# Layer 3 of a four-layer graph network: the order of the weighted sums, of the row factors and of two tiles

## The chip, the cores and the metric

The kernel runs on the 8 cores of one Trainium2 chip. Each core computes one of 8 graphs (batch elements) by itself, with the weights and the adjacency matrix shared; no core talks to another. The metric is the device time of the slowest core in microseconds. TensorE is called PE here, VectorE DVE, ScalarE ACT, GpSimd POOL.

## The reference

The network has four attention layers over 1024 nodes of 128 features, each with a layer norm in front and a residual behind. The change touches the fourth (layer 3), which has 8 heads of 16 features:

```
x_proj = einsum('bnd,hdf->bhnf', x, W)
e = leaky_relu(e_src[..., :, None] + e_dst[..., None, :], 0.2)
e = e + (softplus(beta_tilde) * log(adj + 1e-6))[:, None, :, :]
e = where(adj > 0, e, neg_inf)
attn = softmax(e, axis=-1)
h = einsum('bhij,bhjf->bhif', attn, x_proj)
return h @ W_out.T        # added to x
```

The kernel writes the exponential of the leaky relu as a product. With a factor r of the row i, and c and d of the column j, a weight is max(r, c) * edge * d. DVE computes max(r, c) * edge in one instruction; ACT and POOL compute it as relu(r - c) + c (two passes of ACT) and then times edge (POOL); d is already in the values v3.

## The kernel before, in words

Layer 3 works on tiles of 128 columns j (partitions) by 1024 rows i, one for each head and block of columns: 8 heads by 8 blocks, 64 tiles. A chunk n is four tiles, those of heads 4g to 4g+3 for block c, with g = n // 8 and c = n % 8; tile (n, k) is that of head 4g+k. There are 16 chunks. Chunks 0 to 7 make the sums of heads 0 to 3, chunks 8 to 15 those of heads 4 to 7.

The prologue (on DVE from line 1697 to 1730, on ACT from 1190 to 1207, on PE to 925) makes the maxima, shifts the row terms in two halves (`shift(0)`, `shift(1)`, line 1694), takes their exponential into tB (line 1202), subtracts the maximum from the column terms (dm3), takes c3 and d3 from it, and scales the values by d3 into v3 (line 1729).

A row factor (line 929) spreads the row of one head over 128 partitions: PE multiplies it out of tB into a PSUM slot, in two halves. PSUM has three slots and the accumulators `acc`. DVE reads the factor straight from slot k for its tiles (line 1756). For the tiles begun by ACT, ACT copies the factor to SBUF first (`keep_factors`, line 1210), and those of heads 2 and 6 too, since they are read longer than slot 2 holds them. Factors 3 and 7 go through `acc`, which is the accumulator of the sums as well, so the sums can begin only when both are copied.

`VECTOR_ORDER` is the order in which DVE makes its 44 tiles, `POOL_ORDER` that of the 20 tiles that ACT begins (lines 1226, 1227) and POOL ends (line 537). `SHARED` names the chunks with two tiles for POOL. DVE's tiles go to a ring of 12 buffers, POOL's to one of 8. A tile's buffer comes free when PE has done the chunk of its former tile (`pv3_done`).

All orders are written out by hand; each engine takes its instructions in order and waits for semaphores.

## Time and profile before

| what | us |
|---|---|
| median of 3 runs (slowest core) | 288.68 (286.85 to 290.17) |
| the profiled execution, its own time | 288.15 |
| its span on the slowest core (core 5) | 286.3 |
| spans of the 8 cores | 282.5 to 286.3 |
| layer 3's first DVE tile, start | 220.04 |
| layer 3's last DVE tile, start and duration | 274.48, 1.28 |

The busy shares name each engine with its busy time, its share of the span and its number of instructions. A row of the timeline is start, duration in microseconds, engine, line, operation, output and input with their shapes, and how many instructions it merges; in brackets stands how long the engine had idled and what released it. A row of the chain of waits has start, duration, engine, output, line and count. A row of the stretches has the stretch, its length, busy time of PE, of PE's weight loads, of DVE, ACT and POOL with the number of instructions in brackets, the granted share of PE's full clock of 2.4 GHz (0.50 is 1.2 GHz), the share of the DMA engines and GB/s. Neighbouring instructions of one engine overlap at their ends.

### The profile page before, as it was taken

The page shows a single profiled execution, that of the slowest core. Times are in us where ns is not written, and L with a number is a line of the kernel's source. Part 1 is how long each engine was busy: PE and PEld are TensorE (multiplying, and loading weights), DVE is VectorE, ACT ScalarE, POOL GpSimd, SP SyncE. Part 2 cuts the span into 40 slices and gives each one's busy share as a digit, 9 for nine tenths or more (in the row PEclk, how much of TensorE's full clock was granted, in tenths as well). Part 3 has the DMA queues.
Part 4 walks back from the last instruction along what each step waited for, and adds up shares of the span by engine and source line. Part 5 has one row for each costly group of instructions (what it writes and reads, how often), then busy time and mean ns, then how long its engine had stood idle before and what let it go on. Part 6 is the DMA issues. An engine that isn't in the chain of part 4 may idle for free.

```text
span 286.3 us, 5289 instructions; the slowest of 8 cores (282.5 to 286.3 us)
## 1 busy us (share of the span) xinstructions
PE 253.0 (88%) x2011; PEld 136.7 (48%) x2011; DVE 237.5 (83%) x437; ACT 206.8 (72%) x294; POOL 186.1 (65%) x138
## 2 busy tenths in 40 slices
PE   3979889999997989879999999999997398789885
PEld 3542222223224678846767777777764122122224
DVE  3475989888998798687997999999858999999953
ACT  1354847887776798955899899887644999789921
POOL 7127175797746610139999999999620689977950
PEclk9997979999999999999999999999999669697999
DMA  4999000000000020002440000000000000000001
GB/s 120 209 326 322 25 0 2 1 0 2 0 3 1 0 76 0 2 0 78 143 149 1 2 2 2 0 2 2 3 1 0 0 2 0 0 2 0 0 2 73
DMA packets 3912, 11.15 MB, mean 39 GB/s; under 512 B 688, under 2 KB 944, under 8 KB 3888
## 3 DMA queue, kind: packets, MB, share of 16 engines
q1 hardware_dynamic: 3600, 10.16, 11.5%
q10 hardware_dynamic: 288, 0.66, 1.1%
q8 instruction: 16, 0.26, 0.4%
q14 instruction: 8, 0.07, 0.1%
HBM read 10.29 MB, written 0.52 MB: 38 GB/s over the span
## 4 chain that ended last, share of the span: by engine, by line
PE 46%; DVE 11%; ACT 6%; issue 2%; POOL 0%; DVEq 0%; ACTq 0%; POOLq 0%
PE psum L551 11%; PE acc L975 8%; PE acc L824 6%; PE psum L802 6%; DVE ring L1756 3%; PE psum L787 3%; PE acc L968 2%; DVE tiles L1756 1%; ACT edge L1104 1%; ACT edge L1098 1%; PE psum L929 1%; PE acc L847 1%; DVE ring L1605 1%; DVE hT L1756 1%; ACT tiles L1226 1%
## 5 line engine op out<-in xcount | busy, mean ns | idle before, releaser
L537 POOL TENSOR_TENSOR tiles<-tiles,edge 128x1024 f32<-128x1024 f32 x20 | 46.9, 2379 | 16.9 <-ACT tiles L1227 16.9
L1068 ACT ACTIVATE ring<-psum 128x1024 f32<-128x1024 f32 x32 | 31.1, 1021 | 18.6 <-PE psum L668 18.6
L1605 DVE CUSTOM_DVE_ANT_0 ring<-psum,maskB 128x1024 f32<-128x1024 f32 x32 | 39.0, 1217 | 0.0
L1153 ACT ACTIVATE ring<-ring,small 128x1024 f32<-128x1024 f32 x32 | 36.6, 1145 | 0.2 <-DVE small L1605 0.2
L478 POOL TENSOR_TENSOR xs<-xs,tC 128x512 f32<-128x512 f32 x13 | 20.8, 1599 | 22.4 <-DVE tC L1412 22.4
L975 PE MATMUL acc<-tiles,v 128*32 128x512 f32 x128 | 33.5, 671 | 1.2 <-POOL tiles L537 1.2
L551 PE MATMUL psum<-ident,ring 128*128 128x128 f32 x256 | 33.6, 274 | 0.0
L551 PEld LDWEIGHTS psum<-ident,ring 128*128 128x128 f32 x256 | 29.4, 140 | 5.5 <-issue 1.9
L1756 DVE SCALAR_TENSOR_TENSOR ring<-psum,vn,edge 128x1024 f32<-128x1024 f32 x24 | 29.1, 1278 | 1.6 <-issue 0.6
L498 POOL TENSOR_SCALAR maskB<-v 128x1024 bf16<-128x1024 int32 x8 | 28.9, 3637 | 2.0 <-DVE hn L1310 1.2
L1402 DVE TENSOR_SCALAR ring<-ring 128x1024 f32<-128x1024 f32 x26 | 21.8, 844 | 7.2 <-ACT ring L1068 6.8
L975 PE MATMUL acc<-ring,v 128*32 128x512 f32 x96 | 26.6, 712 | 1.1 <-DVE hT L1756 1.1
L1227 ACT ACTIVATE tiles<-tiles,vn 128x1024 f32<-128x1024 f32 x20 | 23.0, 1149 | 0.7
L409 POOL TENSOR_SCALAR rstd<-mv 128x4 f32<-128x4 f32 (+3 forms) x12 | 2.8, 234 | 31.5 <-DVE mv L1296 24.2
L802 PE MATMUL psum<-stacks 128*128 128x512 f32 x64 | 23.0, 441 | 0.1
L456 POOL TENSOR_SCALAR pair<-maskB 128x512 f32<-128x512 bf16 x6 | 15.0, 2496 | 12.0 <-DVE maskB L1330 11.9
L684 PE MATMUL acc<-ring,ones 128*32 128x512 f32 x128 | 17.9, 633 | 5.1 <-DVE ring L1399 3.1
L824 PE MATMUL acc<-pair,vn 128*32 128x128 f32 x128 | 19.8, 278 | 0.0
L660 PE MATMUL psum<-kq 32*128 32x512 f32 x128 | 19.2, 671 | 0.0
L684 PE MATMUL acc<-ring,vn 128*32 128x512 f32 x128 | 18.0, 637 | 1.1 <-DVE tC L1412 1.1
L1226 ACT ACTIVATE tiles<-pair,vn 128x1024 f32<-128x1024 f32 x16 | 18.2, 1138 | 0.0
L512 POOL TENSOR_TENSOR edge<-edge,mask 128x1024 f32<-128x1024 f32 x8 | 17.0, 2143 | 0.0
(289 smaller groups left out, 676.8 us busy)
## 6 DMA issues: line engine op xcount, KB each, us to landing
edge<-in_adjT SPq DMA_DIRECT2D x8, 512.0 KB, 13.5
v<-in_adj SPq DMA_DIRECT2D x8, 512.0 KB, 3.3
rows<-in_rows ACTq DMA_DIRECT2D x1, 640.0 KB, 9.5
xin<-in_x SPq DMA_DIRECT2D x2, 256.0 KB, 3.4
out<-xs SPq DMA_DIRECT2D x2, 256.0 KB, 2.1
wT<-in_matrices SPq DMA_DIRECT2D x1, 320.0 KB, 15.1
wT<-in_matrices SPq DMA_DIRECT2D x1, 256.0 KB, 5.5
w<-in_L_gnn_W SPq DMA_DIRECT2D x2, 64.0 KB, 14.6
```

Source lines behind the costliest of these rows:

```text
L498: pool.tensor_scalar(maskB[:, c, :], adj_stage[:, c % 2, :].bitcast(I32), 0.0, -BIG, ALU.is_equal, ALU.mult).then_inc(S["maskN_ready"], 1)
L537: pool.tensor_tensor(tile, tile, edge[:, n % T, :], ALU.mult).then_inc(S["p3_pool"], 1)
L551: last = nc.tensor.transpose(dst[:, t * P:(t + 1) * P], src[:, t * P:(t + 1) * P], ident[:])
L684: last = mm(acc[h * DH0:(h + 1) * DH0, k, :], lhs, ring[:, (2 * m + h // 2) % RING, (h % 2) * HALF:(h % 2 + 1) * HALF], start=True, stop=True)
L802: last = mm(slot[1 - w % 2][:, cs], qs[:, h, blk * P:(blk + 1) * P], ks[:, h, cs], start=True, stop=True)
L824: last = mm(ctx2_at(blk)[h * DH0:(h + 1) * DH0], vn[:, c * P + h * DH0:c * P + (h + 1) * DH0], pT[(H0 * blk + h) % PT_RING][:, c * P:(c + ...
L975: last = mm(sums3[32 * h:32 * h + 32, i * HALF:(i + 1) * HALF], v3[:, c, 4 * g + h, :], tile3(n, h)[:, i * HALF:(i + 1) * HALF], start=Fal ...
L1068: go(ring[:, u % RING, :], slot[slot0(u)], ACT.Exp, scale=SCALE).then_inc(S["e0_done"], 1)
L1153: go(ring[:, w % RING, :], ring[:, w % RING, :], ACT.Exp, scale=-1.0, bias=nm2[:, w:w + 1], accum_out=z2[:, w:w + 1]).then_inc(S["p2_ready ...
L1227: go(tile, tile, ACT.Identity, bias=c3[:, c, h:h + 1]).then_inc(S["t3_ready"], 1)
L1605: v.tensor_tensor_reduce(out=ring[:, w % RING, :], in0=slot[1 - w % 2], in1=maskB[:, w // H0, :], scale=-SCALE, scalar=-FLOOR, op0=ALU.add ...
L1756: v.scalar_tensor_tensor(out=tile3(n, k), in0=slot[k], scalar=c3[:, c, h:h + 1], in1=edge[:, c, :], op0=ALU.max, op1=ALU.mult).then_inc(S[ ...
```

## The change

- The constants: chunk 10 and not 9 shares two tiles with POOL (20 tiles as before). The factors are made in the order 2, 3, 0, 1, 7, 4, 6, 5 and copied in the order 3, 2, 7, 6. Two tiles, (0,3) and (1,3), are split.
- A split tile is only relu(r - c) * edge. The missing part, c * edge, is summed by PE from a second product, of the values times c (`v3_scaled`, by ACT) with `edge` itself.
- DVE makes head 2's tiles of chunks 6 and 7 first, then heads 0 and 1; tile (9,2) moves forward.
- PE starts the sums as soon as factor 3 is copied, and sums the eight tiles of chunks 0 and 1 one by one, in the order (0,2), (1,2), (0,0), (0,1), (0,3), (1,0), (1,1), (1,3), each when it is ready. It makes factor 7 in slot 2 after tile (7,2) and before chunk 5; factors 4 and 6 come between chunks 5 and 6, factor 5 between chunks 6 and 7.
- ACT makes the first pass of tile (0,3) straight from `acc` and copies factor 3 after it; it copies factor 7 after tile (7,3), and its c3 and d3 come after both halves of tB.
- DVE's second shift comes right after the first.

```diff
--- before.py
+++ after.py
@@ -61,12 +61,13 @@
 PIECES3 = (range(0, 4), range(4, 7), range(7, 8))
 
 CHUNKS3 = H3 * T // 4
-REFILL = 3
-SHARED = (3, 5, 9, 12)
+SHARED = (3, 5, 10, 12)
+SPLIT3 = ((0, 3), (1, 3))
+SINGLY = 2
 G0_DONE = 13
-FACTORS_SPREAD = (2, 3, 0, 1, 7, 4, 5, 6)
+FACTORS_SPREAD = (2, 3, 0, 1, 7, 4, 6, 5)
 ROW_TILE = 32
-FACTORS_KEPT = (3, 7, 2, 6)
+FACTORS_KEPT = (3, 2, 7, 6)
 
 
 def by_gpsimd(n):
@@ -79,8 +80,8 @@
 POOL_ORDER = [(n, k) for n in range(CHUNKS3) for k in by_gpsimd(n)]
 VECTOR_ORDER = [(0, 2), (1, 2), (0, 0), (0, 1), (1, 0), (1, 1)]
 VECTOR_ORDER += [(n, k) for n in range(2, T - 2) for k in range(4) if k not in by_gpsimd(n)]
-VECTOR_ORDER += [(n, k) for k in range(4) for n in range(T - 2, T) if k not in by_gpsimd(n)]
-VECTOR_ORDER += [(T, 0), (T, 1), (T + 1, 0), (T + 1, 1), (T, 2)]
+VECTOR_ORDER += [(n, k) for k in (2, 0, 1, 3) for n in range(T - 2, T) if k not in by_gpsimd(n)]
+VECTOR_ORDER += [(T, 0), (T, 1), (T + 1, 0), (T + 1, 1), (T, 2), (T + 1, 2)]
 VECTOR_ORDER += [(n, k) for n in range(T + 2, CHUNKS3 - 2) for k in range(4) if k not in by_gpsimd(n)]
 VECTOR_ORDER += [(n, k) for k in range(4) for n in range(CHUNKS3 - 2, CHUNKS3) if k not in by_gpsimd(n)]
 
@@ -141,7 +142,7 @@
     "r3_psum fac3_ready v3_ready "
 
 
-    "p3_ready t3_ready p3_pool pv3_done o3_ready on3_psum on3_read cn3_ready cT3_psum cT3_ready o3_psum x_done")
+    "p3_ready v3c_ready t3_ready p3_pool pv3_done o3_ready on3_psum on3_read cn3_ready cT3_psum cT3_ready o3_psum x_done")
 
 
 class Links:
@@ -225,6 +226,7 @@
         cn3 = hn[:]
         v3 = sb("v3", [P, T, H3, SLOT3])
 
+        v3_scaled = sb("v3_scaled", [P, len(SPLIT3), SLOT3])
         bnst = sb("bnst", [P, T, 6])
         mv = sb("mv", [P, T, 2])
         rstd, minus_half = (sb(n, [P, T]) for n in ("rstd", "minus_half"))
@@ -346,6 +348,10 @@
             if k in by_gpsimd(n):
                 return pool_ring3[POOL_ORDER.index((n, k)) % len(pool_ring3)]
             return ring3[VECTOR_ORDER.index((n, k)) % len(ring3)]
+
+        def v3c(n, k):
+
+            return v3_scaled[:, SPLIT3.index((n, k)), :]
 
 
         sums3 = acc[:].rearrange("p i c -> p (i c)")
@@ -944,40 +950,80 @@
                 row_factors((2, 3), (slots[2], accs))
                 pe.wait_ge(S["v3_ready"], 1)
                 row_factors((0, 1), slots)
-                pe.wait_ge(S["fac3_ready"], 1)
-                row_factors((7,), (accs,))
-                for n in range(CHUNKS3):
+
+                def empty_rows(g):
+
+                    for i in range(NH):
+                        mm(sums3[:, i * HALF:(i + 1) * HALF], sv3[0:1, g * P:(g + 1) * P],
+                           empty_row[:, i * HALF:(i + 1) * HALF], start=True, stop=False)
+
+                def tile_ready(n, k):
+
+                    if k in by_gpsimd(n):
+                        pe.wait_ge(S["p3_pool"], POOL_ORDER.index((n, k)) + 1)
+                    else:
+                        pe.wait_ge(S["p3_ready"], VECTOR_ORDER.index((n, k)) + 1)
+                    if (n, k) in SPLIT3:
+                        pe.wait_ge(S["v3c_ready"], SPLIT3.index((n, k)) + 1)
+
+                def weighted(n, k, i):
+
                     g, c = n // T, n % T
-                    if n == T - REFILL:
-
-                        for k in range(3):
-                            pe.wait_ge(S["p3_ready"], VECTOR_ORDER.index((T - 1, k)) + 1)
-                            row_factors((4 + k,), slots[k:k + 1])
-                    if n == G0_DONE:
-
-                        pe.wait_ge(S["o3_ready"], 1)
-                        pe.wait_ge(S["p3_ready"], VECTOR_ORDER.index((CHUNKS3 - 1, 0)) + 1)
-                        transpose_blocks(sums3_nat[0], tA).then_inc(S["on3_psum"], 1)
-                    if c == 0:
-
-                        if g == 0:
-                            pe.wait_ge(S["fac3_ready"], 2)
-                        else:
-                            pe.wait_ge(S["o3_ready"], 1)
-                        for i in range(NH):
-                            mm(sums3[:, i * HALF:(i + 1) * HALF], sv3[0:1, g * P:(g + 1) * P],
-                               empty_row[:, i * HALF:(i + 1) * HALF], start=True, stop=False)
-
-                    pe.wait_ge(S["p3_ready"], tiles_until(VECTOR_ORDER, n))
-                    pe.wait_ge(S["p3_pool"], tiles_until(POOL_ORDER, n))
+                    rs, cs = slice(32 * k, 32 * k + 32), slice(i * HALF, (i + 1) * HALF)
+                    if (n, k) in SPLIT3:
+                        mm(sums3[rs, cs], v3c(n, k), edge[:, c, cs], start=False, stop=False)
+                    return mm(sums3[rs, cs], v3[:, c, 4 * g + k, :], tile3(n, k)[:, cs],
+                              start=False, stop=(c == T - 1))
+
+                def chunk(n):
+
+                    for k in range(4):
+                        tile_ready(n, k)
                     for i in range(NH):
-                        for h in range(4):
-                            last = mm(sums3[32 * h:32 * h + 32, i * HALF:(i + 1) * HALF], v3[:, c, 4 * g + h, :],
-                                      tile3(n, h)[:, i * HALF:(i + 1) * HALF],
-                                      start=False, stop=(c == T - 1))
+                        for k in range(4):
+                            last = weighted(n, k, i)
                         if n == CHUNKS3 - 1 and i == 0:
                             last.then_inc(S["pv3_done"], 1)
                     last.then_inc(S["pv3_done"], 1)
+
+                def refill(k):
+
+                    pe.wait_ge(S["p3_ready"], VECTOR_ORDER.index((T - 1, k)) + 1)
+                    row_factors((4 + k,), slots[k:k + 1])
+
+                pe.wait_ge(S["fac3_ready"], 1)
+                empty_rows(0)
+
+                singly = [nk for nk in VECTOR_ORDER if nk[0] < SINGLY]
+                singly.insert(4, (0, 3))
+                singly.append((1, 3))
+                for at, (n, k) in enumerate(singly):
+                    tile_ready(n, k)
+                    for i in range(NH):
+                        last = weighted(n, k, i)
+                    if (n, k) == (0, 3):
+                        last.then_inc(S["pv3_done"], 1)
+                last.then_inc(S["pv3_done"], 1)
+                for n in range(2, T - 3):
+                    chunk(n)
+                pe.wait_ge(S["p3_ready"], VECTOR_ORDER.index((T - 1, 2)) + 1)
+                pe.wait_ge(S["fac3_ready"], 2)
+                row_factors((7,), (slots[2],))
+                chunk(T - 3)
+                refill(0)
+                pe.wait_ge(S["fac3_ready"], 3)
+                row_factors((6,), (slots[2],))
+                chunk(T - 2)
+                refill(1)
+                chunk(T - 1)
+                pe.wait_ge(S["o3_ready"], 1)
+                empty_rows(1)
+                for n in range(T, CHUNKS3):
+                    if n == G0_DONE:
+
+                        pe.wait_ge(S["p3_ready"], VECTOR_ORDER.index((CHUNKS3 - 1, 0)) + 1)
+                        transpose_blocks(sums3_nat[0], tA).then_inc(S["on3_psum"], 1)
+                    chunk(n)
                 for i in range(2):
                     pe.wait_ge(S["o3_ready"], i + 2)
                     transpose_half(sums3_nat[1], tC, i).then_inc(S["on3_psum"], 1)
@@ -1200,10 +1246,9 @@
                     cs = slice(i * HALF, (i + 1) * HALF)
                     act.wait_ge(S["s3_shifted"], i + 1)
                     go(tB[:, cs], tA[:, cs], ACT.Exp, scale=-(1 - ALPHA)).then_inc(S["r3_ready"], 1)
-                    if i == 0:
-                        act.wait_ge(S["dm3_ready"], 1)
-                        go(c3, dm3, ACT.Exp, scale=1 - ALPHA)
-                        go(d3, dm3, ACT.Exp, scale=ALPHA).then_inc(S["c3_ready"], 1)
+                act.wait_ge(S["dm3_ready"], 1)
+                go(c3, dm3, ACT.Exp, scale=1 - ALPHA)
+                go(d3, dm3, ACT.Exp, scale=ALPHA).then_inc(S["c3_ready"], 1)
 
                 def keep_factors(h, src):
                     act.wait_ge(S["r3_psum"], FACTORS_SPREAD.index(h) + 1)
@@ -1211,7 +1256,6 @@
 
                 accs = acc[:].rearrange("p i c -> p (i c)")
                 act.wait_ge(S["nc3_ready"], 1)
-                keep_factors(3, accs)
                 for n in range(CHUNKS3):
                     g, c = n // T, n % T
                     for k in by_gpsimd(n):
@@ -1221,15 +1265,29 @@
                         if before >= 0:
                             act.wait_ge(S["pv3_done"], POOL_ORDER[before][0] + 1)
 
-                        act.wait_ge(S["fac3_ready"], FACTORS_KEPT.index(h) + 1)
+                        if n == 0:
+                            act.wait_ge(S["r3_psum"], FACTORS_SPREAD.index(h) + 1)
+                        else:
+                            act.wait_ge(S["fac3_ready"], FACTORS_KEPT.index(h) + 1)
                         tile = tile3(n, k)
-                        link(go(tile, fac3[h], ACT.Relu, bias=nc3[:, c, h:h + 1]))
-                        go(tile, tile, ACT.Identity, bias=c3[:, c, h:h + 1]).then_inc(S["t3_ready"], 1)
+                        factor = accs if n == 0 else fac3[h]
+                        if (n, k) in SPLIT3:
+
+                            go(tile, factor, ACT.Relu, bias=nc3[:, c, h:h + 1]).then_inc(S["t3_ready"], 1)
+                            if n == 0:
+                                keep_factors(3, accs)
+                                act.wait_ge(S["v3_ready"], 1)
+                            go(v3c(n, k), v3[:, c, h, :], ACT.Copy,
+                               scale=c3[:, c, h:h + 1]).then_inc(S["v3c_ready"], 1)
+                        else:
+                            link(go(tile, factor, ACT.Relu, bias=nc3[:, c, h:h + 1]))
+                            go(tile, tile, ACT.Identity, bias=c3[:, c, h:h + 1]).then_inc(S["t3_ready"], 1)
 
                     if n == 1:
-                        keep_factors(7, accs)
                         act.wait_ge(S["p3_ready"], VECTOR_ORDER.index((1, 2)) + 1)
                         keep_factors(2, slot[2])
+                    if n == T - 1:
+                        keep_factors(7, slot[2])
                     if n == T:
                         keep_factors(6, slot[2])
                     if n == T + 1:
@@ -1707,6 +1765,7 @@
                                 ALU.mult).then_inc(S["dmax3_ready"], 1)
                 shift(0)
 
+                shift(1)
                 v.wait_ge(S["v3_psum"], 1)
                 view = psum[:, 0:2, :].rearrange("p s (k c) -> p (s k) c", c=256)
                 v.wait_ge(S["dmaxb3_psum"], 1)
@@ -1714,7 +1773,6 @@
                 v.tensor_tensor(dm3, view[:, :, P:P + H3], repeat(dmaxb3[:], T),
                                 ALU.subtract).then_inc(S["dm3_ready"], 1)
 
-                shift(1)
                 v.wait_ge(S["hsum_psum"], 1)
                 v.tensor_copy(sums[:, :, 0:DH3], acc[:, 1, 0:P].rearrange("p (h f) -> p h f",
                               h=H3)).then_inc(S["sums3_read"], 1)
```

## Rows read from the trace of the kernel before

**Rows 1.** The page, the line with the busy time of PE and DVE.
```profile
PE 253.0 (88%) x2011; PEld 136.7 (48%) x2011; DVE 237.5 (83%) x437; ACT 206.8 (72%) x294; POOL 186.1 (65%) x138
```

**Rows 2.** The chain of waits, in order of time, at its end.
```profile
264.84 7.24 DVE ring L1756 x6
...
274.62 3.69 PE acc L975 x32
```

**Rows 3.** The timeline of DVE in layer 3: first tile, waits, last tiles.
```profile
220.04 7.24 DVE L1756 SCALAR_TENSOR_TENSOR ring<-psum,vn,edge 128x1024 f32<-128x1024 f32 x6 [0.43 <-PE acc L929]
...
236.24 6.05 DVE L1756 SCALAR_TENSOR_TENSOR ring<-psum,vn,edge 128x1024 f32<-128x1024 f32 x5 [0.61 <-issue]
...
252.38 4.86 DVE L1756 SCALAR_TENSOR_TENSOR ring<-psum,vn,edge 128x1024 f32<-128x1024 f32 x4 [0.56 <-PE acc L975]
...
262.44 2.48 DVE L1756 SCALAR_TENSOR_TENSOR tiles<-psum,vn,edge 128x1024 f32<-128x1024 f32 x2 [0.43 <-PE acc L975]
...
273.28 1.28 DVE L1756 SCALAR_TENSOR_TENSOR hT<-psum,vn,edge 128x1024 f32<-128x1024 f32 x1 [0.21 <-DVE hn L1739]
274.48 1.28 DVE L1756 SCALAR_TENSOR_TENSOR tC<-psum,vn,edge 128x1024 f32<-128x1024 f32 x1
```

**Rows 4.** Stretches of 4 us: busy times, then the granted clock of PE.
```profile
222.00:226.00 4.00, 0.29 (x2) 0.00 (x0) 4.00 (x4) 3.94 (x5) 2.38 (x2) 0.80 0.00 0
226.00:230.00 4.00, 3.34 (x4) 1.16 (x4) 4.00 (x5) 3.97 (x5) 2.48 (x2) 0.50 0.00 0
...
242.00:246.00 4.00, 2.40 (x8) 0.70 (x8) 4.00 (x5) 3.97 (x4) 4.00 (x2) 0.86 0.00 0
246.00:250.00 4.00, 3.58 (x14) 0.73 (x16) 4.00 (x4) 2.26 (x3) 4.00 (x3) 0.50 0.00 0
```

**Rows 5.** The timeline of PE: empty rows, steps of chunks 0 and 1.
```profile
226.66 3.77 PE L968 MATMUL acc<-maskB,vn 1*128 1x512 f32 x4 [4.37 <-ACT pair L1210]
...
230.37 1.08 PE L975 MATMUL acc<-ring,v 128*32 128x512 f32 x3
...
231.22 1.07 PE L975 MATMUL acc<-ring,v 128*32 128x512 f32 x3
...
234.64 0.61 PE L975 MATMUL acc<-ring,v 128*32 128x512 f32 x3
...
235.08 0.60 PE L975 MATMUL acc<-ring,v 128*32 128x512 f32 x3
```

**Rows 6.** The timeline: DVE's second shift, ACT's second half, DVE's v3.
```profile
217.34 0.74 DVE L1694 TENSOR_SCALAR tA<-psum,dmax 128x512 f32<-128x512 f32 x1
...
218.12 0.63 ACT L1202 ACTIVATE tB<-tA 128x512 f32<-128x512 f32 x1 [0.26 <-DVE tA L1694]
...
218.40 1.22 DVE L1729 TENSOR_TENSOR v<-psum,vn 128x1024 f32<-128x1024 f32 x1
```

**Rows 7.** The timeline of PE: factors 2 and 3, and factor 7.
```profile
218.80 0.70 PE L929 MATMUL psum<-tB,ident 32*128 32x512 f32 x2 [1.17 <-ACT tB L1202]
...
218.81 0.70 PE L929 MATMUL acc<-tB,ident 32*128 32x512 f32 x2
...
219.33 0.59 PE L929 MATMUL psum<-tB,ident 32*128 32x512 f32 x2
...
221.17 1.13 PE L929 MATMUL acc<-tB,ident 32*128 32x512 f32 x4 [0.36 <-ACT pair L1210]
```

**Rows 8.** The timeline of ACT: factor 3 copied, POOL's first tile begun.
```profile
220.09 1.02 ACT L1210 ACTIVATE pair<-acc 128x1024 f32<-128x1024 f32 x1 [1.34 <-PE acc L929]
221.15 1.15 ACT L1226 ACTIVATE tiles<-pair,vn 128x1024 f32<-128x1024 f32 x1
...
222.33 1.15 ACT L1227 ACTIVATE tiles<-tiles,vn 128x1024 f32<-128x1024 f32 x1
```

**Rows 9.** The timeline of POOL: its first tiles and its last seven.
```profile
223.62 4.68 POOL L537 TENSOR_TENSOR tiles<-tiles,edge 128x1024 f32<-128x1024 f32 x2 [11.83 <-ACT tiles L1227]
...
259.13 16.47 POOL L537 TENSOR_TENSOR tiles<-tiles,edge 128x1024 f32<-128x1024 f32 x7 [1.64 <-ACT tiles L1227]
```

## The prediction

> **What bounds the kernel now.** I read the busy shares first, then the chain of waits, then the timelines of layer 3. Over the span PE and DVE are the busiest [rows 1], but the change touches layer 3 alone, the last 66 us. There the chain of waits runs mostly through DVE's tiles of line 1756 and ends in PE's last sums [rows 2]. DVE starts its 44 tiles at 220.04 and its last one ends at 275.76 [rows 3]. Six take 7.24 us and the last of them 1.28, so one takes (7.24 - 1.28) / 5 = 1.19 us net of overlap, and 44 take 52.4. The normalisation between them takes 1.3, from the end of the six tiles that start at 264.84 to 273.28. The rest are three waits of 0.61, 0.56 and 0.43 us: a buffer of DVE's ring came free late, because PE was late with chunks 1, 5 and 8. The row of 220.04 has a fourth, 0.43 us, for the first row factor. So layer 3 holds about 2.0 us that faster supply could give back; what lies behind the last tile (sums, transposes, output product) isn't touched.
>
> Why PE is late is in the stretches and in PE's timeline. The granted clock is 0.80 in 222 to 226, 0.50 in 226 to 230, 0.86 in 242 to 246 and 0.50 in 246 to 250 [rows 4]: it fell from 2.4 to 1.2 GHz after PE had idled 4.37 us, and again in the refills. A step of four products on the four column groups has a pitch of 0.85 us at 1.2 GHz (230.37 to 231.22) and 0.44 at 2.4 (234.64 to 235.08) [rows 5]; a chunk is four steps, 3.4 or 1.7 us.
>
> **The change part by part.**
>
> *Second shift moved up.* Now it starts at 217.34, behind the wait for the v3 products and two small operations; the exponential of tB follows at 218.12 and the first factors at 218.80 [rows 6, 7]. Behind the first shift it runs about 0.9 us earlier, and so do these. The large v3 product on DVE (218.40, 1.22 us) keeps its place, since its own inputs c3 and d3 now stand behind the second tB; that costs 0.2 at most. DVE's first tile starts when v3 ends, near 219.6: gain 0.4 us (0 to 0.45).
>
> *Factor 3 copied after the first tile, factor 7 off the accumulators, two tiles split.* Today ACT copies factor 3 (220.09, 1.02 us) before the first POOL tile, then makes that tile in two passes of 1.15 us [rows 8]. Now the first pass reads PSUM at once and the second is gone. POOL starts about 3 us earlier than 223.62. POOL's 20 tiles ended at 275.60, level with DVE [rows 9]; after the change they end some 4 us earlier and hide beside DVE. I cost this at nothing. Without that cover, POOL's idle times (1.64 us is the one in rows 9) would be the price. The two small products of v3 on ACT are hidden behind the same slack.
>
> *PE starts its sums early.* The empty rows waited for factor 7's copy until 226.66, and took 3.77 us at 1.2 GHz [rows 5]. Now they wait for the copy of factor 3 only: start near 221.3, end near 223.1 at 2.4 GHz. So PE gains 5 to 7 us at first.
>
> *Tile by tile.* It then sums eight tiles each by itself. A tile is four passes in one column group, 1.7 us at 2.4 GHz; the split ones are eight passes, 3.4 us. How much of them runs side by side no row of before shows: all its chunks interleave the groups. Upper bound: where a group's passes hold up those behind them, and only the last two overlap with the next group, I count 28 steps, 12.0 us at 2.4 GHz and 24 at 1.2. Lower bound: side by side, limited by group 3 (16 passes, 6.8 us) and by the arrival of tiles. DVE's fourteenth tile reuses the buffer of (1,2) and waits for chunk 1, near 219.6 + 13 x 1.19 = 235.1. The ends are 230 side by side and 235.1 one behind the other at 2.4 GHz, both without a wait; 247 at 1.2 GHz, a wait of 12 us. Rows 7 show the first passes of factors 2 and 3, four products, all at 218.80 and 218.81 and the second passes at 219.33. So a product's second pass does not hold up the next products in other groups. I take the side-by-side end: the wait of 0.61 goes, and nothing takes its place.
> The Trainium skill, TensorE: Matmul & The Clock Gate, Part 3, What overlaps and what doesn't, says that matmuls start and end strictly in program order; by that rule the count of 28 steps would be nearer. The trace agrees only in part, since passes do overtake in rows 7.
>
> *Refills among the chunks, head 2 first.* Today three refills stand ahead of chunk 5, so chunk 5 was late (the 0.56 us), but factors 4, 5 and 6 were there when DVE reached (8,0). Now PE's order is factor 7, chunk 5, factor 4, factor 6, chunk 6, factor 5, chunk 7. Let 0 be the start of DVE's tile (7,0). (7,2), two tiles ahead, is ready at -1.1. Factor 7 takes 1.13 us [rows 7], chunk 5 ends at 1.8, factor 4 at 2.7 and factor 6 at 3.5 (two steps of 0.44 us each), chunk 6 at 5.2, factor 5 at 6.2. DVE wants (8,0) at 3.6, so nothing waits there; it wants (8,1) at 4.8 and waits 1.5 us. That is at 2.4 GHz. At 1.2 GHz every term doubles: factor 4 is there at 6.0 and factor 5 at 13, waits of 2.5 and together 8.3 us. The clock was low in most of this stretch today [rows 4], when PE had little to do there. It has more now, but ahead of factor 7 it idles again, for chunk 4 is done and chunk 5 now stands behind that factor. I take one third of the way between the ends, 1.5 + 6.8 / 3 = 3.8 us, since only part of the stretch should be slow; both ends stay in the range. ACT's copy of factor 7 must come ahead of factor 6: 1.02 us like the copy in rows 8, hidden under chunk 5. Behind PE's new waits (tile (7,2), and the copy of factor 7) stand chunks 5 and 6 and so all later sums; DVE's ring needs chunk 5 only for its tile 26, which comes after both waits.
>
> *SHARED 9 to 10.* DVE keeps 44 tiles and POOL 20. It is costed at nothing. The wait of 0.43 for chunk 8 goes, since the DVE stream reaches that buffer later than PE fills it.
>
> *Sum.* -0.4 - 0.61 - 0.56 - 0.43 + 3.8 = +1.8 us. The profiled execution took 288.15; the median of the runs shown is 288.68, 0.5 above. The forecast is 288.15 + 1.8 + 0.5 = 290.4 us.
>
> **The rivals.**
>
> *Tile-by-tile sums become the bound.* Place: PE between 223 and 247, DVE's fourteenth tile. Eight tiles one behind another use one column group at a time, and if the clock is then at 1.2 GHz, DVE waits up to 12 us. It decides from the point where chunk 1 ends after 235.1. For it: the clock fell just here before [rows 4], and empty rows of one input row did not bring it back: it was 0.50 all through 226 to 230 with PE busy 3.34 of 4 us. Against it: the overlap in rows 7, and PE no longer idles 4.37 us. With the factor chain then at 2.4 GHz (1.5 us): -2.0 + 12 + 1.5 = +11.5, less when it is half overlapped: 293 to 300, taken at 298.
>
> *The factor chain stays at 2.4 GHz.* PE has four factors and three chunks in 9 us there and hardly idles, unlike today. Then it is -2.0 + 1.5 = -0.5, 288.2 us. Against it is the idle time ahead of factor 7.
>
> *Nothing waits (faster).* If chunk 6 and factor 5 are early enough, all 2.0 us come back: 286.7; with one low-clock stretch fewer near the last sums, about 285. It decides where factor 5 lands less than 4.8 us after (7,0) starts. Against it: its terms sum to 6.2 even at full clock.
>
> **Chances.** Forecast case 0.45 (its own range 287.5 to 294), tile-by-tile bound 0.25, chain at full clock 0.20, nothing waits 0.10. This kernel can tell about 1%, 2.9 us, from no change: 285.8 to 291.6. Of the forecast case a third ends above 291.6. Slower 0.15 + 0.25 = 0.40; the last case ends below 285.8 most of the time and the others seldom, faster 0.09; within 1% 0.51. Range 286.0 to 300.0: it leaves out about 0.1 on either side.
>
> **What would show it.** Right: first DVE tile near 219.6; no wait of DVE for chunk 1; a wait of DVE ahead of (8,1), released by a factor product of PE, of 1.5 to 6 us; POOL done several us ahead of DVE. Wrong: a wait of several us for the sums in DVE's ring near 235 with PE busy; or DVE without a wait from start to end; or a last sum that waits for POOL.

## The result

The changed kernel takes 291.29 us (median of 20 runs, 288.66 to 293.63), the kernel before 288.25 us in 20 runs beside them: a ratio of 1.0086, with a 95% interval of 1.0058 to 1.0115. Medians here are of all executions, while ratios compare the means of the fast ones alone, without those in which one die lags or which lie over 1.5% above the kernel's fastest; so the cost of the change is 2.5 us by the ratio and 3.0 by the medians. Forecast were 290.4 us. The profiled execution took 292.64 us, with a span of 290.8 on its slowest core; the page of the changed kernel answers to [rows 1]:

```profile
PE 255.2 (88%) x2019; PEld 139.4 (48%) x2019; DVE 239.0 (82%) x437; ACT 204.9 (70%) x294; POOL 186.2 (64%) x138
...
PEclk9997999999999899999999999999999997979979
```

PE has eight passes more, of the split tiles, and the clock (in tenths, by slice of 7.3 us) dips three times in layer 3, which begins in slice 30. The shares hardly move: the change moves waits. The layers ahead start the last one at another moment on each core, so I count from one fixed point of the prologue on DVE, the second of its three reductions to `dmax` (core 1 of the profile after: 215.25). The texts of the experiments call it the first maximum. Waits of DVE are counted from start to start, less the pitch of 1.19 us, so they are some 0.1 larger than the idle time in brackets.

```
us from that reduction        before, core 5   after, core 1   difference
first tile starts                   6.18             5.51        -0.67
waits at tiles 14, 27, 35      0.70+0.64+0.52        none        -1.86
waits at (8,0) and (8,1)            none          1.17+2.57      +3.74
last tile ends                     61.89            63.09        +1.20
from there to the end              10.55            12.46        +1.91
total                              72.44            75.55        +3.11
```

The differences of the first three lines add up to that of the fourth, and with the rest to the total. Core 5 is the profiled one of before; its eight cores total 72.25 to 73.56, since the wait at tile 14 lies between 0.58 and 1.44. After, six cores stand at 75.5 to 75.7, core 6 at 73.85 and core 3 at 72.96. Against the other cores of before, core 1 is thus 2.0 to 3.3 longer.

The profile is one execution. In the 20 that were timed, the slowest core has a mean granted clock of 0.971 to 0.976 in twelve (median 290.8 us) and of 0.953 to 0.959 in eight (median 292.6). A clock of 0.953 over a span of 290.7 is 27 us at 1.2 GHz, 10 more than core 1 had in the profile (0.971). Core 0 of an experiment below (chunk 9 shared) had as much, 28 us, and its waits at (8,0) and (8,1) were far longer, 3.0 and 5.7 us. So a part of the executions probably had those waits too; no trace of the changed kernel shows it.

The timeline of DVE after, core 1 (start, us, then what ran, how many, and the idle time ahead with its releaser), beside [rows 3]:

```profile
219.63 1.22 DVE L1787 TENSOR_TENSOR v<-psum,vn 128x1024 f32<-128x1024 f32 x1
220.76 7.23 DVE L1814 SCALAR_TENSOR_TENSOR ring<-psum,vn,edge 128x1024 f32<-128x1024 f32 x6
...
235.06 7.24 DVE L1814 SCALAR_TENSOR_TENSOR ring<-psum,vn,edge 128x1024 f32<-128x1024 f32 x6
...
248.16 1.28 DVE L1814 SCALAR_TENSOR_TENSOR tiles<-psum,vn,edge 128x1024 f32<-128x1024 f32 x1 [1.09 <-PE psum L935]
251.92 1.28 DVE L1814 SCALAR_TENSOR_TENSOR tiles<-psum,vn,edge 128x1024 f32<-128x1024 f32 x1 [2.48 <-PE psum L935]
253.12 7.23 DVE L1814 SCALAR_TENSOR_TENSOR ring<-psum,vn,edge 128x1024 f32<-128x1024 f32 x6
...
277.06 1.27 DVE L1814 SCALAR_TENSOR_TENSOR tC<-psum,vn,edge 128x1024 f32<-128x1024 f32 x1
```

On this core no ring row has a bracket any more. The two rows that have one are released by line 935, the row factors. The chain of waits names what they waited for, and what ended the kernel:

```profile
242.35 1.13 PE psum L935 x4
243.48 3.22 PE acc L975 x16
246.69 2.20 PE psum L935 x8
248.89 1.85 PE acc L975 x16
250.75 1.08 PE psum L935 x4
...
277.40 5.37 PE acc L975 x32
```

These are, in PE's order: factor 7, chunk 5, factors 4 and 6, chunk 6, factor 5. Without a wait DVE would have started (8,0) at 247.0; it started it at 248.16 and (8,1) at 251.92. Chunk 5 took 3.22 us where chunk 6 took 1.85. The last sums took 5.37, where [rows 2] have 3.69. PE's timeline shows where it had nothing to do:

```profile
222.86 1.98 PE L957 MATMUL acc<-maskB,vn 1*128 1x512 f32 x4 [0.82 <-ACT pair L1255]
...
226.54 0.62 PE L974 MATMUL acc<-edge,v_scaled 128*32 128x512 f32 x1
226.94 0.64 PE L975 MATMUL acc<-ring,v 128*32 128x512 f32 x3
226.99 0.59 PE L974 MATMUL acc<-edge,v_scaled 128*32 128x512 f32 x1
...
232.14 0.59 PE L974 MATMUL acc<-edge,v_scaled 128*32 128x512 f32 x1
...
242.35 1.13 PE L935 MATMUL psum<-tB,ident 32*128 32x512 f32 x4 [2.55 <-DVE ring L1814]
...
268.95 1.92 PE L975 MATMUL acc<-tiles,v 128*32 128x512 f32 x16 [2.75 <-POOL tiles L543]
272.33 1.09 PE L552 MATMUL psum<-ident,tA 128*128 128x128 f32 x8 [1.46 <-DVE ring L1814]
277.40 0.62 PE L975 MATMUL acc<-ring,v 128*32 128x512 f32 x2 [2.13 <-DVE hT L1814]
```

and the stretches of 4 us show the clock (us, busy times of PE, weight loads, DVE, ACT, POOL, then the granted clock):

```profile
239.00:243.00 4.00, 1.45 (x12) 0.30 (x4) 4.00 (x4) 3.89 (x4) 4.00 (x3) 1.00 0.00 0
243.00:247.00 4.00, 4.00 (x22) 0.97 (x20) 4.00 (x4) 3.33 (x3) 3.19 (x2) 0.60 0.00 0
...
274.00:278.00 4.00, 1.87 (x20) 0.47 (x16) 3.75 (x5) 0.00 (x0) 1.82 (x1) 0.99 0.00 0
278.00:282.00 4.00, 4.00 (x27) 1.25 (x20) 0.34 (x1) 0.06 (x1) 0.00 (x0) 0.58 0.02 4
```

Twice the clock fell to 1.2 GHz behind idle time of PE in a place that held something up: for chunk 5, and for the last sums. The dip between them, in chunk 8, held up nothing. The kernel before has its last sums at full clock (core 5):

```profile
278.00:282.00 4.00, 3.69 (x28) 2.61 (x25) 1.36 (x4) 1.86 (x4) 0.00 (x0) 1.00 0.00 0
```

GpSimd has its slack. It starts at 222.03 and its last eight tiles end at 275.81, 2.5 us ahead of DVE's last one:

```profile
222.03 4.68 POOL L543 TENSOR_TENSOR tiles<-tiles,edge 128x1024 f32<-128x1024 f32 x2 [8.86 <-ACT tiles L1276]
...
257.04 18.77 POOL L543 TENSOR_TENSOR tiles<-tiles,edge 128x1024 f32<-128x1024 f32 x8 [2.39 <-ACT tiles L1284]
```

### The profile page after: what moved, and what is told of

It is laid out like the page before. It is cut to its first block, busy times and chain, and to the rows that moved or that the text cites. A ratio compares the mean times of both kernels' runs of the same rounds, so it can differ in the third digit from the quotient of the medians.

```text
span 290.8 us, 5319 instructions; the slowest of 8 cores (283.9 to 290.8 us)
## 1 busy us (share of the span) xinstructions
PE 255.2 (88%) x2019; PEld 139.4 (48%) x2019; DVE 239.0 (82%) x437; ACT 204.9 (70%) x294; POOL 186.2 (64%) x138
## 4 chain that ended last, share of the span: by engine, by line
PE 55%; DVE 24%; ACT 8%; DMA 5%; issue 5%; POOL 1%; SPq 0%; DVEq 0%; ACTq 0%; POOLq 0%
PE psum L557 10%; DVE ring L1814 7%; PE acc L830 6%; PE psum L808 6%; PE acc L690 6%; PE acc L975 6%; DMA edge<-in_adjT 4%; PE psum L793 3%; PE psum L666 3%; ACT ring L1114 2%; DVE tiles L1814 2%; PE psum L935 2%; DVE ring L1460 2%; PE psum L674 1%; DVE edge L1417 1%
## 5 line engine op out<-in xcount | busy, mean ns | idle before, releaser
L975 PE MATMUL acc<-tiles,v 128*32 128x512 f32 x128 | 35.4, 671 | 3.9 <-POOL tiles L543 2.7
L975 PE MATMUL acc<-ring,v 128*32 128x512 f32 x96 | 28.7, 694 | 2.1 <-DVE hT L1814 2.1
L1460 DVE TENSOR_SCALAR ring<-ring 128x1024 f32<-128x1024 f32 x26 | 23.3, 901 | 5.3 <-ACT ring L1114 4.9
L690 PE MATMUL acc<-ring,ones 128*32 128x512 f32 x128 | 17.3, 612 | 6.8 <-DVE ring L1457 3.3
L462 POOL TENSOR_SCALAR pair<-maskB 128x512 f32<-128x512 bf16 x6 | 15.4, 2562 | 11.7 <-DVE maskB L1388 11.6
L1284 ACT ACTIVATE tiles<-tiles,vn 128x1024 f32<-128x1024 f32 x18 | 20.7, 1150 | 0.6
L1814 DVE SCALAR_TENSOR_TENSOR tiles<-psum,vn,edge 128x1024 f32<-128x1024 f32 x12 | 14.7, 1276 | 3.6 <-PE psum L935 3.6
```

Source lines behind the costliest of these rows:

```text
L690: last = mm(acc[h * DH0:(h + 1) * DH0, k, :], lhs, ring[:, (2 * m + h // 2) % RING, (h % 2) * HALF:(h % 2 + 1) * HALF], start=True, stop=True)
L975: return mm(sums3[rs, cs], v3[:, c, 4 * g + k, :], tile3(n, k)[:, cs], start=False, stop=(c == T - 1))
L1460: v.tensor_scalar(tile, tile, E_LO, E_HI, ALU.max, ALU.min).then_inc(S["p0_ready"], 1)
L1814: v.scalar_tensor_tensor(out=tile3(n, k), in0=slot[k], scalar=c3[:, c, h:h + 1], in1=edge[:, c, :], op0=ALU.max, op1=ALU.mult).then_inc(S[ ...
```

## The experiments

All ratios are to the kernel before, run beside each variant on the same chip. The intervals of most variants overlap with each other or span 1, so what a part is worth is read from single cores and not from the medians. Totals and waits are of single cores, counted as in the table. Edits are to the changed kernel unless said otherwise.

**Which part of the new wait is order: factor 5 ahead of chunk 6.**

```diff
-                chunk(T - 2)
                 refill(1)
+                chunk(T - 2)
                 chunk(T - 1)
```

> The changed kernel with one thing moved: PE makes factor 5 before chunk 6 and not after it. Theory A: the waits of DVE ahead of (8,0) and (8,1), 1.2 and 2.6 us on seven of eight cores, are the new cost, and the second comes from chunk 6 standing ahead of factor 5. Then the wait ahead of (8,1) falls from 2.6 to under 0.6 us, that ahead of (8,0) stays at 1.2, and the kernel takes 2.0 to 2.6 us less than the changed one, some 288.9 us; if DVE being earlier also keeps PE's clock up before the last sums, another 1.7 us less. Rival B, the sums tile by tile are what costs: no difference, 291.3. Rival C, POOL's tiles come late because ACT's copies of the factors wait for PE: PE then waits for POOL instead, and less than 1 us is won.

Measured: 289.19 us, ratio 0.9995 (0.9957 to 1.0034). Its DVE, core 7:

```profile
247.75 1.28 DVE L1814 SCALAR_TENSOR_TENSOR tiles<-psum,vn,edge 128x1024 f32<-128x1024 f32 x1 [1.09 <-PE psum L935]
249.47 1.28 DVE L1814 SCALAR_TENSOR_TENSOR tiles<-psum,vn,edge 128x1024 f32<-128x1024 f32 x1 [0.43 <-PE psum L935]
```

On six cores the wait at (8,1) falls from 2.57 to 0.52, the one at (8,0) stays, and the last tile ends at 61.03 instead of 63.09. One statement in another place is worth 2.1 us at DVE's last tile. The rest behind the last tile was 10.8 here, 1.7 less, which the edit doesn't touch. With both, the layer is 3.7 us shorter on these cores, but the median only 2.1; in four of the twelve executions the slowest core had a granted clock of 0.964 or 0.965, where this one has 0.982, and 289.4 us or more.

**Is the sum tile by tile a cost or a gain: chunks 0 and 1 summed whole.**

```diff
-                for at, (n, k) in enumerate(singly):
-                    ...
-                for n in range(2, T - 3):
+                for n in range(T - 3):
                     chunk(n)
```

> The changed kernel with chunks 0 and 1 summed as whole chunks, four tiles at once, instead of tile by tile; all else stays, the early start and the split tiles too. Theory A: PE is not the bound there, so whole chunks bring no wait of DVE at its fourteenth tile (0 to 0.7 us), and the time stays at 291.3 within 0.7. Rival B, tile by tile costs PE: 1 us or more faster. Rival D, tile by tile is what removed the wait for chunk 1 of before (0.6 to 1.4 us over the cores): that wait comes back, 292 to 292.7.

Measured: 292.78 us, 1.0131 (1.0080 to 1.0181). No core waits at tile 14, so the tile-by-tile sums aren't what removed the wait: that the sums start early is. All eight cores have a stretch at 1.2 GHz between 8 and 15 us in, where two of eight have it after the change. Seven cores have the waits and totals seen after the change (73.8 to 75.7). Core 2 has its clock at 1.2 GHz twice as long around factor 7: waits of 2.74 and 2.57, total 77.28. The median lies just above all that was expected. The intervals of the two ratios overlap, so what the sums tile by tile gain isn't settled. On one core of the change they do cost something: core 3 has its clock at 1.2 GHz from 8.4 to 15.2 us in, and DVE waits 0.74 us at tile 14. Core 4 here has the same stretch, 8.3 to 15.1, and no wait.

**Which part is clock: products that add nothing, in PE's idle time.** A 128x128 matrix of zeros times a tile that is there anyway, added to `acc`: two products ahead of factor 7, two, one and two ahead of chunks 12, 13 and 14.

```diff
+                def add_nothing(products):
+                    for i in range(products):
+                        mm(acc[:, i % NH, :], zeros[:], edge[:, 0, 0:HALF], start=False, stop=False)
...
+                add_nothing(2)
                 pe.wait_ge(S["p3_ready"], VECTOR_ORDER.index((T - 1, 2)) + 1)
...
+                    if n in (12, 13, 14):
+                        add_nothing(2 - (n == 13))
                     chunk(n)
```

> The changed kernel with products by a zero matrix added where PE idled: two ahead of factor 7, two ahead of chunks 12 and 14 and one ahead of chunk 13; they add zero to the sums. Theory A: the low clock near 241 to 247 and near 278 to 281 costs 1.2 us at (8,0), about 0.5 us at (8,1) and 1.7 to 1.9 us behind DVE's last tile. All cores then look like the one core whose clock stayed up there: no wait at (8,0), 2.1 us at (8,1), 10.7 us from the last tile to the end; 3.4 us less, some 287.9. Rival E: the waits are only the order of the work, and the clock is a by-sight: less than 1 us is won, or the added products delay factor 7 and it is slower.

Measured: 287.72 us, 0.9987 (0.9954 to 1.0020), although PE does 7 products more. All eight cores stand at 72.2 to 72.4. Core 2:

```profile
242.46 3.66 DVE L1824 SCALAR_TENSOR_TENSOR tiles<-psum,vn,edge 128x1024 f32<-128x1024 f32 x3
248.14 1.28 DVE L1824 SCALAR_TENSOR_TENSOR tiles<-psum,vn,edge 128x1024 f32<-128x1024 f32 x1 [2.02 <-PE psum L937]
```

The third of the tiles in the first row is (8,0): no wait. That of (8,1) is 2.10. This is the chain at full clock, measured, and the low clock in these two places costs 3.2 us of total.

**The second shift right behind the first, with c3 and d3 after both halves of tB, in the kernel before.** This is the change's first step without the others.

> The kernel before with the second shift right behind the first and c3, d3 after both halves of tB; nothing else. Theory: DVE's first tile starts 0.67 us earlier after the first maximum (5.51 in place of 6.18), and the kernel is 0.2 to 0.7 us faster, 287.6 to 288.0. Rival: the ring of DVE then waits longer for chunk 1, which PE finishes no earlier (the empty rows still wait for factor 7), and no time is won.

Measured: 287.68 us, 0.9978 (0.9945 to 1.0011). The first tile starts at 5.51, as after the whole change, so this step is the source of the 0.67. It isn't told apart from no change: on six cores the wait at tile 14 is 0.8 to 1.5, since chunk 1 has not become earlier.

**Both remedies at once.** Factor 5 ahead of chunk 6, and all zero products.

> The changed kernel with factor 5 ahead of chunk 6 and with the products by zero that fill PE's idle times. Theory A: the two cures are for two causes and add up: no wait at (8,0), 0.2 us at (8,1), DVE's last tile ends 59.6 us after the first maximum (before 62.4, changed kernel 63.1), 10.75 us behind it; 2.6 us less than before, some 285.6. Rival F: with the waits gone DVE meets the next one (its ring, waiting for chunk 8, 0.5 us before, or POOL, whose last tile ended 0.8 us ahead of DVE's without the wait): 1 to 2 us of it are given back, 287.

Measured: 286.85 us, 0.9971 (0.9947 to 0.9996). On seven cores DVE waits 0.19 in all and its last tile ends at 59.53, but the rest is 11.6 to 11.7. Core 3 shows why:

```profile
271.49 1.98 PE L999 MATMUL acc<-edge,zeros 128*128 128x512 f32 x4
273.41 0.62 PE L977 MATMUL acc<-ring,v 128*32 128x512 f32 x2
```

The zero products ahead of chunk 14 no longer fall into idle time; chunk 14 stands behind them. Filler has to be placed for the schedule in which it runs.

**Zero products ahead of factor 7 alone.**

> The changed kernel with only the two products by zero ahead of factor 7. Theory A splits the clock's share: the wait at (8,0) goes (1.17 us), the one at (8,1) becomes 2.1 us, and the last DVE tile ends at 61.45 us after the first maximum; the low clock behind it may stay (12.5 us) on the cores where PE idles ahead of chunk 14, or go to 10.8: between 1.6 and 3.4 us less than the changed kernel, 288 to 289.7. Rival: the clock falls at the next idle time anyway, and less than 1 us is won.

Measured: 288.82 us, 1.0030 (1.0007 to 1.0052). Six cores have only the wait of 2.10, a last tile at 61.44 and a rest of 10.8 to 11.2, total 72.2 to 72.6. Core 0 has the rest of 12.65 (total 74.1), and core 3, whose clock fell early in the layer, gets 0.32 and 2.58 in spite of the products (75.4). Keeping one stretch at full clock moves where the others fall, so it isn't a sum of independent terms.

**The split tiles made in two passes by ACT again.**

> The changed kernel with tiles (0,3) and (1,3) made in two passes of ACT as before, and PE's four further products gone; factor 3 is still copied behind the first tile. Theory A: both are off the path, POOL starts 1.15 us later and PE's sums too, no wait of DVE changes, 291.3 within 0.5. Rival: the split is what lets PE finish chunk 1 in time: a wait of DVE at its fourteenth tile of 0.5 us or more. The other side: PE has four products less, and DVE waits less.

Measured: 290.19 us, 1.0082 (1.0048 to 1.0116): not told apart from the change. GpSimd starts at 7.97 instead of 6.78. Six cores have only the wait at (8,1), 2.5 us, two have 1.57 and 2.57, and all but one have the rest of 12.5. So the extra products of the split are not the cost at (8,1). Whether they cost anything at (8,0) stays open: five totals are 74.3 to 74.5 here, 1.2 less than after the change, since the clock stayed up through factor 7 and chunk 5 on those cores.

**GpSimd takes tile (9,2) instead of (10,2), as before.**

```diff
-SHARED = (3, 5, 10, 12)
+SHARED = (3, 5, 9, 12)
```

> The changed kernel with chunk 9, not 10, sharing two tiles with POOL, as before. I costed this at nothing. Theory A: ACT's copy of the sums of heads 0 to 3 then stands behind two tiles of chunk 9 instead of one, 2.2 us later, chunk 8 is summed later and DVE's wait for it (0.5 us before) comes back; 0 to 0.7 us slower than the changed kernel. Rival: nothing changes.

Measured: 291.75 us, 1.0118 (1.0073 to 1.0162). Six cores have the same waits and totals as after the change, and the expected wait for chunk 8 doesn't come back. DVE is late by the waits at (8,0) and (8,1) here too, so this doesn't show that it would stay away without them. Cores 0 and 2 show what else can come, core 0:

```profile
246.12 1.28 DVE L1814 SCALAR_TENSOR_TENSOR tiles<-psum,vn,edge 128x1024 f32<-128x1024 f32 x1 [2.91 <-PE psum L935]
253.00 1.28 DVE L1814 SCALAR_TENSOR_TENSOR tiles<-psum,vn,edge 128x1024 f32<-128x1024 f32 x1 [5.59 <-PE psum L935]
```
```profile
240.00:244.00 4.00, 4.00 (x20) 0.67 (x18) 3.21 (x3) 3.33 (x3) 2.37 (x3) 0.50 0.00 0
244.00:248.00 4.00, 4.00 (x12) 1.31 (x16) 1.28 (x1) 0.24 (x1) 2.33 (x1) 0.50 0.00 0
248.00:252.00 4.00, 4.00 (x18) 0.90 (x12) 0.00 (x0) 3.87 (x4) 0.72 (x1) 0.50 0.01 4
```

PE is busy without a break and the clock stays at 1.2 GHz: waits of 3.0 and 5.7, together 8.7, total 79.5. That is the other end of the term, measured. As it befell one core in other versions too (below), I don't put it down to this edit.

**Factor 5 ahead, and zero products ahead of factor 7 alone.**

> The changed kernel with factor 5 ahead of chunk 6 and the two products by zero ahead of factor 7 only. In the run with all fillings the last sums started 0.9 us late, behind two added products. Theory A: without those the last DVE tile still ends at 59.5 us after the first maximum and the rest takes 10.8 instead of 11.6 us; 0.8 us less than that run, 2.0 to 2.6 less than before, 285.6 to 286.1. Rival: the low clock behind the last tile comes back where nothing fills PE's idle time (12.4 us), and it is slower than with all fillings.

Measured: 286.19 us, 0.9925 (0.9886 to 0.9964): less than both kernels, with an interval that leaves out 1; against the kernel before that is 0.75%. Core 7:

```profile
245.24 5.05 DVE L1822 SCALAR_TENSOR_TENSOR tiles<-psum,vn,edge 128x1024 f32<-128x1024 f32 x4
...
272.23 0.36 DVE L1803 RECIPROCAL vn<-psum 128x32 f32<-128x32 f32 x1 [0.49 <-PE psum L554]
```

Four tiles in 5.05 us: (8,0) and (8,1) are among them, with 0.19 of wait. The rest is 10.8. The totals are 70.3 to 71.0, but 72.35 on core 0, and the last tile ends at 60.1 instead of the 59.5 expected: DVE now waits for the transposes ahead of the normalisation, 1.7 to 2.0 us in all instead of 1.28. On seven cores the clock is at 1.2 GHz for 3.4 us just ahead of it; on core 6, where it isn't, the 1.28 remain.

**Factor 6 on the two other groups of rows of PE, in that version,** so that factors 4 and 6 could run side by side.

> The same, and factor 6 on the other two row groups of PE, so that it runs beside factor 4 and not behind it. Theory A: the 0.2 us wait at (8,1) goes, nothing else: the same within 0.2 us. If the remaining wait were larger on more cores than the profiles show, 0.5 us would be won.

Measured: 286.34 us, 0.9928 (0.9889 to 0.9966), the same. The wait of 0.19 was expected to go and stayed on most cores.

**The last sums by themselves.** The zero products ahead of chunks 12, 13 and 14 alone, nothing at factor 7.

> The changed kernel with products of a 128x128 zero matrix in the last sums alone: two ahead of chunk 12, one ahead of chunk 13, two ahead of chunk 14; nothing at factor 7. Theory A (the rest behind DVE's last tile is a second loss, due to the clock of PE in the last sums): DVE still waits 1.17 us at (8,0) and 2.57 at (8,1), its last tile still ends 63.08 us behind the first maximum, and the rest comes down from 12.46 to 10.8: total 73.9, median 289.5 to 290.0. Theory B (the rest is longer because DVE is late against GpSimd and PE, the clock there is only a companion): the rest stays at 12 or more and the median at 291.3. Bad end: the added products stand in the way of chunk 14, the rest is 11.6 as where they were added together with the factor moved: 290.5.

Measured: 290.57 us, 1.0051 (1.0010 to 1.0093). Core 0:

```profile
269.52 1.09 PE L554 MATMUL psum<-ident,tA 128*128 128x128 f32 x8 [0.40 <-DVE ring L1823]
274.59 0.62 PE L977 MATMUL acc<-ring,v 128*32 128x512 f32 x2 [0.21 <-DVE hT L1823]
```
```profile
275.00:279.00 4.00, 3.88 (x37) 1.42 (x30) 0.67 (x2) 1.19 (x2) 0.00 (x0) 1.00 0.02 4
```

On this core and five others the waits at (8,0) and (8,1) are those of the change, 1.18 and 2.57, the last tile ends at 63.08 as before the edit, and the rest is 10.8. It is 10.7 to 11.2 on all eight cores, with the clock at 2.4 GHz. Six cores total 73.8 to 74.3. So the rest is a loss of its own, due to the clock in the last sums, worth 1.7 us, as theory A had it. The median came down by 0.7 only and missed what was expected: core 1 had the waits of 3.0 and 5.7 this time, total 78.8, and the kernel is as slow as its slowest core. In five of the twelve executions the slowest core has this core's clock, 0.964, and a span of 289.1 or 289.2.

## Why the prediction came out as it did

**The bound and the kind of loss: right.** Waits for DVE's ring vanish and a wait for row factors comes in ahead of (8,1). The table has -1.86 against the forecast -1.60 (the difference is the way of counting) and +3.74 against +3.8. The total is closer to the forecast than its parts: the forecast started from 288.65 us, 0.4 above the median of before in the comparison, so its +1.8 stands against a measured +2.5 by the ratio, or +3.0 by the medians.

**The first tile: mis-sized.** Gained were 0.67 us, 0.4 were taken, with 0.45 as the upper end. The 0.4 is there: the bracket of 0.43 at the first tile [rows 3] is gone. The rest is in two steps that I had without a gain. "Keeps its place" for the product of the values: it ended at 5.76 (218.40 + 1.22 - 213.86, [rows 6]) and now ends at 5.60, 0.16 earlier. And the tile doesn't start "when v3 ends" but 0.09 ahead of that, at 220.76 against 219.63 + 1.22. The experiment with the shift alone gives the same 5.51.

**The factor chain: right in its order, short at full clock, and in the middle partly luck.** At 2.4 GHz it is 2.1 us where I counted 1.5; at 1.2 GHz 8.7 where I counted 8.3. Core 3, at full clock, shows the 0.6: factors 4 and 6 took 1.9 us from start to the next chunk where 1.7 were counted, each chunk 1.9 where 1.7, and factor 5 1.1 where 1.0. "One third of the way" was a choice, and what the trace has is a clock at 0.60 through chunk 5 and full again by chunk 6. "Nothing waits there", of (8,0), holds at full clock alone: as it ran, (8,0) waited 1.17. The choice was sound in its reason, PE idle for 2.55 us ahead of factor 7. The closeness of 3.74 to 3.8 is not evidence for the one third.

**Tile by tile: right that it isn't the bound, but its time was counted too short.** Side by side, 6.8 us were counted for the eight tiles; on core 1 they took 8.9, from 224.76 to about 233.7. (The pass at 232.14 is the last one from `edge` in (1,3), and two of 0.43 follow.) DVE's fourteenth tile began at 235.06 + 1.19 = 236.25, so 2.5 us were to spare. The first tile explains most of the difference. Of the seven passes in the row of 224.76, the first four are those of (0,2), one behind another; the other three start with (1,2), (0,0) and (0,1) at 226.51 to 226.53, and the split tile (0,3) at 226.54. DVE had (0,0) ready at 224.4, but in PE's order it stands behind (1,2), which uses the same column group as (0,2). The passes at 226.94 are the second ones of the three products ahead of (0,3), whose own first pass had already started. So a product doesn't start before the one ahead of it has started, but a second pass doesn't hold up the products behind it in other groups. The Trainium skill, TensorE: Matmul & The Clock Gate, Part 3, What overlaps and what doesn't, has matmuls start and end strictly in program order. The trace agrees for whole products; it is their passes that interleave.

"The wait goes, and nothing takes its place" holds on seven cores. On core 3 the granted clock was 0.50 in that stretch, and the rival came in a small size, 0.74 us instead of 12:

```profile
222.00:226.00 4.00, 4.00 (x12) 0.94 (x14) 4.00 (x5) 3.97 (x4) 3.25 (x3) 0.50 0.02 4
```
```profile
232.68 6.05 DVE L1814 SCALAR_TENSOR_TENSOR ring<-psum,vn,edge 128x1024 f32<-128x1024 f32 x5 [0.66 <-issue]
```

**What lies behind the last tile: wrong.** The prediction said it "isn't touched" and had no term for it. It grew by 1.9 us on six of eight cores. Since DVE came late, PE stood idle 2.75, 1.46 and 2.13 us in the last chunks (before: the longest was 1.21), its clock fell, and the last sums took 5.37 us. The last experiment shows it by itself. With this term the sum would have been +3.7, and with the measured gain at the first tile +3.4; the layer of core 1 is 3.1 longer than that of core 5 before. Idle time alone doesn't settle it: core 6 after the change, and the version with factor 5 ahead, had idle times of about the same size and their clocks stayed up. What decides on which core it falls stays open.

**GpSimd: right in sign, mis-sized by the step that was costed at nothing.** It starts 3.0 us earlier, as forecast, but ends 2.5 us ahead of DVE, not some 4. With chunk 9 shared instead of chunk 10 it ends 4.1 ahead on the six cores with the same waits of DVE. ACT shows the difference, ahead of its copy of the sums of heads 0 to 3, after the change and then with chunk 9 shared (core 1 of both):

```profile
253.72 1.02 ACT L1295 ACTIVATE tA<-acc 128x1024 f32<-128x1024 f32 x1 [1.54 <-PE acc L975]
```
```profile
251.78 1.00 ACT L1295 ACTIVATE tA<-acc 128x1024 f32<-128x1024 f32 x1
```

With one tile and not two of chunk 9 in front of that copy, ACT reaches it before PE has done chunk 7, waits 1.54 us, and hands its next tiles on later. It costs nothing, as the slack holds.

**The other rivals.** The chain at full clock is core 3 of the change:

```profile
240.00:244.00 4.00, 4.00 (x28) 1.10 (x24) 4.00 (x4) 3.56 (x4) 2.41 (x2) 1.00 0.00 0
```
```profile
246.71 1.28 DVE L1814 SCALAR_TENSOR_TENSOR tiles<-psum,vn,edge 128x1024 f32<-128x1024 f32 x1 [2.02 <-PE psum L935]
```

Total 72.96, with the wait of 0.74 at tile 14 in it; the cores of before have 72.25 to 73.56. It was real, but on one core of eight, and the time is that of the slowest. "Nothing waits" decides where factor 5 lands less than 4.8 us after (7,0): it took 8.5. The experiment that moved it and kept the clock ahead of factor 7 comes within 0.2 us of that point and gave 286.2, where the rival had 286.7.

## What to carry to other kernels

When a refill moves behind other work, add up the whole queue in front of it against the moment when its reader wants it, at both levels of the clock; here the order alone was worth 2.1 us and the clock 3.2. Late supply also leaves the other engine idle later on, so cost the end of the kernel anew, even where no line of it changes. Products with zeros in idle time can pay more than they cost, but only where they really fall into idle time. An order of small sums that is harmless at one level of the clock can cost at the other. And the slowest core decides: look at the clock and the waits of all cores, not only those of the profiled one.

## What was not expected of the hardware

The same program, on each core with its own graph, shows a clock that falls at other moments on each core, and the outcomes are discrete: totals of 72.96, 73.85 and 75.5 to 75.7 after the change, and in three of the variants a core or two with 77.3 to 79.5. What sets the moment stays open. Seven added 128x128 products shortened the kernel by 3.6 us (291.29 to 287.72).
